# The mixture-of-experts phase rebuilt: router product turned round, a two-bit threshold search, ranks by matmul, normalisation on ScalarE

## The edit

The function is rewritten; these are its parts:

- Router: the router weights, padded with zeros to 32 columns, are the stationary operand and x moves, 512 tokens at a time, with four chunks in four column groups of the array. The logits come out with experts on partitions, ScalarE adds the bias, and they are transposed. This happens in two rounds of four chunks, each with its own softmax. 5 expert tiles, not 12, are computed before the search.
- Search: 15 steps, each tries three candidates (three counts, one matmul of three columns), and 16 expert matmuls are placed in a step.
- Ties: the equality mask is transposed by matmul and its running count is a product with triangular and all-ones bfloat16 matrices. The gates are two sets of products that add up in PSUM.
- 27 of the 32 tiles are scheduled for copying ahead of the gates; the last ones are computed beside the last stage.
- Last stage: VectorE scales and adds the residual of 12 tiles in one instruction, ScalarE scales and GpSimd adds the other 20; the normalisation of all 32 moves from VectorE to ScalarE.

```diff
-    EARLY = 3 * NT // 8
-    BITS = 30
+    ROUND = 4
+    EARLY = 5
+    STEPS = 15
+    PER_STEP = 16
...
 # TensorE, router
-                for r in range(R):
-                    for k in range(KT):
-                        last = pe.matmul(psL[chunk % 2][:, r, :], raw[:, chunk, k, r * P:(r + 1) * P], rw_sb[:, k, :],
+                for k in range(KT):
+                    for i in range(ROUND):
+                        last = pe.matmul(psL[HD * i:HD * (i + 1), :], rw_sb[:, k, :], raw[:, ROUND * n + i, k, :],
+                                         start=(k == 0), stop=(k == KT - 1), tile_position=(0, HD * i))
...
+            z_tile(0)
+            logits(0)
+            z_tile(1)
+            by_token(0)
+            z_tile(2)
+            z_tile(3)
+            logits(1)
...
 # VectorE, search
-            for n in range(BITS):
+            for n in range(STEPS):
+                old, new = thr[n % 2], thr[(n + 1) % 2]
-                dve.tensor_tensor(cand[:, :], thr[:, :], bits[:, n:n + 1], ALU.bitwise_or).then_inc(cand_done, 1)
+                dve.tensor_scalar(cand[:, :], bits[:, 3 * n:3 * n + 3], old[:, 0:1], None, ALU.bitwise_or).then_inc(cand_done, 1)
-                dve.tensor_scalar(junk[:, :], ST[:, :], cand[:, :].bitcast(F32), None, ALU.is_ge, ALU.add,
-                                  accum_out=cnt[:, 0:1]).then_inc(cnt_done, 1)
+                for i in range(3):
+                    dve.tensor_scalar(junk[:, i, :], ST[:, :], cand[:, i:i + 1].bitcast(F32), None, ALU.is_ge, ALU.add,
+                                      accum_out=cnt[:, i:i + 1]).then_inc(cnt_done, 1)
...
-                dve.tensor_tensor(thr[:, :].bitcast(F32), thr[:, :].bitcast(F32), taken[:, :], ALU.max).then_inc(thr_done, 1)
+                dve.tensor_reduce(new[:, 0:1].bitcast(F32), old[:, :].bitcast(F32), AX.X, ALU.max).then_inc(thr_done, 1)
...
 # TensorE, after the search
+            for _ in range(12):
+                next(late, None)
+            for r in range(R):
+                last = pe.matmul(psT[:, r * P:(r + 1) * P], eq[:, r * P:(r + 1) * P], c.ident_b[:, :], start=True, stop=True)
...
+            for r in range(R):
+                for i in range(r + 1):
+                    last = pe.matmul(psL[:, r * P:(r + 1) * P], eqT[:, i, :], (upto if i == r else every)[:, :], start=(i == 0), stop=(i == r))
+            for _ in range(12):
+                next(late, None)
...
 # last stage: VectorE sums, ScalarE normalises
+                dve.scalar_tensor_tensor(out=z[:, t, :], in0=z[:, t, :], scalar=gates[:, t:t + 1], in1=raw[:, t // R, t % R, :],
+                                         op0=ALU.mult, op1=ALU.add).then_inc(sum_dve, 1)
-                        dve.tensor_scalar(z[:, t, :], z[:, t, :], mv[:, t, 0:1], rstd[:, t:t + 1],
-                                          ALU.subtract, ALU.mult).then_inc(y_norm, 1)
+                    act.activation(z[:, t, :], z[:, t, :], ACT.Identity, scale=rstd[:, t:t + 1], bias=shift[:, t:t + 1]).then_inc(y_norm, 1)
```

More of the change, by code:

```diff
@@ L1355, in moe_phase @@
     W = R * P
-    EARLY = 3 * NT // 8
-    EARLY_CHUNKS = EARLY // R + 1
-    BITS = 30
-    HALVES = [1 << n for n in range(W.bit_length() - 1)]
+    ROUND = 4
+    EARLY = 5
+    BY_DVE = 3
+    STEPS = 15
+    PER_STEP = 16
+    READY = EARLY + (6 + STEPS * PER_STEP + 12) // 12
+    AHEAD = EARLY + (6 + STEPS * PER_STEP + 24) // 12
     ctx = ExitStack()
@@ L1366, in sem, with bank @@
             return c.semaphore(f"m_{n}")
+        def bank(n, shape):
+            return ctx.enter_context(nc.psum_tensor(f"m_{n}", shape, F32))
         raw = sb("raw", [P, NC, KT, W])
         z = sb("z", [P, NT, H])
[L1370 removed]
+        w = [sb("w_hi", [P, KT, H], F32R), sb("w_lo", [P, KT, H], F32R)]
+        x_hi, x_lo = ([sb(f"x_{n}{i}", [P, KT, W], F32R) for i in (0, 1)] for n in ("hi", "lo"))
@@ L1376, in moe_phase @@
+        L = sb("L", [P, W])
+        lg, e = sb("lg", [P, R, ROUND, NE]), sb("e", [P, R, ROUND, NE])
+        row = sb("row", [P, 3, R, ROUND])
         probs = sb("probs", [P, R, NC, NE])
         ST = sb("ST", [P, W])
[L1378 to L1383, removed]
+        junk = sb("junk", [P, 3, W], BF16)
@@ L1384, in moe_phase @@
+        eq, eqT = sb("eq", [P, W], BF16), sb("eqT", [P, R, P], BF16)
+        above, equal = sb("above", [P, W]), sb("equal", [P, W])
+        thr = [sb(f"thr{i}", [P, 4], I32) for i in (0, 1)]
+        cand, bits = sb("cand", [P, 3], I32), sb("bits", [P, STEPS * 3], I32)
+        cnt, need = sb("cnt", [P, 5]), sb("need", [P, 1])
         gates = sb("gates", [P, NT])
         stats, mv = sb("stats", [P, NT, 6]), sb("mv", [P, NT, 2])
-        vare, rstd = sb("vare", [P, NT]), sb("rstd", [P, NT])
@@ new lines, in moe_phase @@
+        psL, psLT, psT = bank("psL", [P, W]), bank("psLT", [P, R, P]), bank("psT", [P, W])
+        psZ = [bank(f"psZ{i}", [P, H]) for i in range(3)]
+        psC, psG = bank("psC", [P, 4]), bank("psG", [P, R, NC])
+        pad_done, router_in, const_in = sem("pad_done"), sem("router_in"), sem("const_in")
+        eb_in = sem("eb_in")
+        w_in, w_hi_done, w_lo_done = sem("w_in"), sem("w_hi_done"), sem("w_lo_done")
+        raw_in = [sem(f"raw_in{i}") for i in range(NC)]
+        x_hi_done, x_lo_dve, x_lo_pool = sem("x_hi_done"), sem("x_lo_dve"), sem("x_lo_pool")
@@ new lines, in moe_phase @@
+        l_psum, l_done, lt_psum = sem("l_psum"), sem("l_done"), sem("lt_psum")
+        max_done, sub_done, exp_done, sum_done, inv_done, probs_done = (
+            sem(n) for n in ("max_done", "sub_done", "exp_done", "sum_done", "inv_done", "probs_done"))
+        t_psum, st_done, bits_done, upto_done = sem("t_psum"), sem("st_done"), sem("bits_done"), sem("upto_done")
+        z_psum, z_done, z_copied, z_biased = sem("z_psum"), sem("z_done"), sem("z_copied"), sem("z_biased")
+        cand_done, cnt_done, cnt_psum, taken_done, thr_done = (
+            sem(n) for n in ("cand_done", "cnt_done", "cnt_psum", "taken_done", "thr_done"))
@@ L1414, in moe_phase, with split_lo, wait_lo, of_pool @@
         block = ctx.enter_context(nc.Block())
[L1416 to L1423, removed]
-            else:
[L1425 to L1430, removed]
+        def split_lo(eng, chunk, done):
+            eng.wait_ge(x_hi_done, chunk + 1)
+            eng.tensor_tensor(x_lo[chunk % 2][:, :, :], raw[:, chunk, :, :], x_hi[chunk % 2][:, :, :].bitcast(F32), ALU.subtract).then_inc(done, 1)
+        def wait_lo(eng, chunk):
+            if chunk < BY_DVE:
+                eng.wait_ge(x_lo_dve, chunk + 1)
+            else:
+                eng.wait_ge(x_lo_pool, chunk + 1 - BY_DVE)
+        def of_pool(t):
+            return t % R < (3 if t // R % 2 == 0 else 2)
+        def pool_sums(t):
+            return sum(of_pool(i) for i in range(t))
         @block.sync
@@ new lines, in add, with rsqrt @@
+            def add(t):
+                if t % R == 0:
+                    pool.wait_ge(raw_in[t // R], 2 * 16)
+                pool.wait_ge(scaled, pool_sums(t) + 1)
+                pool.tensor_tensor(z[:, t, :], z[:, t, :], raw[:, t // R, t % R, :], ALU.add).then_inc(sum_pool, 1)
+            def rsqrt(q):
+                at = slice(q * R, (q + 1) * R)
+                pool.wait_ge(y_vare, q + 1)
+                pool.tensor_tensor(rstd[:, at], vare[:, at], c.neg_half[:, :].to_broadcast([P, R]), ALU.pow).then_inc(y_rstd, 1)
@@ new lines, in _ @@
+            for t in range(EARLY, AHEAD):
+                bias(t)
+                if t % R == R - 1 and BY_DVE <= t // R + 2 < NC:
+                    split_lo(pool, t // R + 2, x_lo_pool)
+            for q in range(NC):
+                for t in range(q * R, q * R + R):
+                    if of_pool(t):
+                        add(t)
+                    if t % R == 0 and q:
+                        rsqrt(q - 1)
+                    if t % R and q < 2 and AHEAD + 3 * q + t % R - 1 < NT:
+                        bias(AHEAD + 3 * q + t % R - 1)
@@ L1497, in _, with copy_z @@
             act.activation(w_flat[0], w_raw_flat, ACT.Copy).then_inc(w_hi_done, 1)
[L1498 to L1501, removed]
+            split_hi(1)
+            biased_logits(0)
+            exponential(0)
+            split_hi(2)
+            biased_logits(1)
+            exponential(1)
             act.wait_ge(t_psum, 1)
             act.activation(ST[:, :], psT[:, :], ACT.Copy).then_inc(st_done, 1)
-            split_hi(EARLY_CHUNKS)
-            for t in range(EARLY, NT):
+            def copy_z(t):
                 act.wait_ge(z_psum, t + 1)
@@ L1508, in _ @@
                     act.wait_ge(w_lo_done, 1)
-                act.activation(z[:, t, :], psZ[t % 2][:, :], ACT.Copy).then_inc(z_copied, 1)
-                if t % R == R - 1 and t // R + 2 < NC:
+                act.activation(z[:, t, :], psZ[t % 3][:, :], ACT.Copy).then_inc(z_copied, 1)
+            for t in range(EARLY, READY):
+                copy_z(t)
+                if t % R == R - 1 and BY_DVE <= t // R + 2 < NC:
```

(168 more changed lines are left out.)

222 lines of the change are left out of this document (93 added, 129 removed).

## What the kernel has to compute

```python
k = bs * C / NUM_EXPERTS                      # 4096 / 16 = 256 tokens for each expert
logits = xf @ router_w + router_b             # 4096 x 16
S = softmax(logits, axis=-1)
G, idx = top_k(S.T, k)                        # each expert takes its 256 highest tokens
out = einsum('ekh,hd->ekd', xf[idx], expert_w) + expert_b      # one weight for all experts
y[idx] += G[..., None] * out
x = layernorm(x + y)
```

## Where the time went without the edit

| what | value |
|---|---|
| time, median of 3 runs | 3760.0 us (3759.7 to 3761.07) |
| the profiled execution's own time, and its span | 3760.89 us, 3758.9 us |
| mean granted TensorE clock over the span | 0.943 |
| busy over the whole span | PE 90%, DVE 58%, ACT 37%, POOL 27% |
| expert phase: first load of x issued, end | 3489.4 us, 3758.9 us |
| stage between search and last stage (ties, gates) | 3683 to 3697 us |
| last of the eight 1 MB loads of x issued; median to landing | 3504.4 us, 14.2 us |
| page, L899, attention: products of 32 columns in four column groups, 128x512 moving | 3072 instructions of 504 ns mean, PE busy with them 331.9 us |

### Its profile

How to read it: one execution, slowest core, us unless ns; L and a number is a source line. 1 busy time by engine, 2 the same in 40 slices (tenths; PEclk the granted TensorE clock), 3 DMA queues, 4 the chain that set the end, 5 groups by cost and what they waited for, 6 DMA issues and landing times. The chain is left out here.

```text
span 3758.9 us, 50585 instructions
## 1 busy us (share of the span) xinstructions
PE 3388.9 (90%) x18956; PEld 2271.8 (60%) x18956; DVE 2195.6 (58%) x4225; ACT 1402.9 (37%) x2586; POOL 1019.0 (27%) x1470
## 2 busy tenths in 40 slices
PE   6999999999996999999999995988999999987772
PEld 4555555555543888888888884555555555543661
DVE  3555455455452657767658654655766666654258
ACT  2453443443432323323233222443544554443112
POOL 2121121121112213213123113433333333321035
PEclk9999999999998999999999997989999999998686
DMA  8345454444423212213214104554554453531322
GB/s 149 60 83 101 71 90 102 69 77 102 62 26 129 79 45 101 90 36 114 76 46 143 45 14 127 87 84 60 113 89 75 96 88 58 107 51 46 123 90 90
DMA packets 180900, 309.41 MB, mean 82 GB/s; under 512 B 16177, under 2 KB 66609, under 8 KB 174513
## 3 DMA queue, kind: packets, MB, share of 16 engines
q1 hardware_dynamic: 178608, 305.64, 37.4%
q10 hardware_dynamic: 2048, 0.53, 0.1%
HBM read 146.20 MB, written 58.72 MB: 55 GB/s over the span
## 5 line engine op out<-in xcount | busy, mean ns | idle before, releaser
L762 DVE TENSOR_REDUCE a_nmax<-a_s 128x1 f32<-128x512 f32 (+3 forms) x1536 | 806.8, 553 | 773.3 <-PE a_s L862 393.2
L721 ACT ACTIVATE a_PT<-a_st 128x512 f32<-128x512 f32 (+3 forms) x1536 | 701.5, 489 | 779.8 <-PE a_st L883 756.1
L883 PE MATMUL a_st<-a_q_stack,a_k_stack 97*128 97x512 f32 (+3 forms) x1536 | 551.5, 402 | 76.8 <-DMA a_q_stack<-a_nmax_T 67.8
L642 POOL TENSOR_SCALAR_AFFINE_SELECT a_PT<-a_PT 128x128 f32<-128x128 f32 x1024 | 308.7, 308 | 1052.0 <-ACT a_PT L721 1041.0
L859 PE MATMUL a_s<-a_k_stack,a_q_stack 96*128 96x512 f32 (+3 forms) x1536 | 548.0, 395 | 31.5 <-DVE a_nmax L762 27.2
L883 PEld LDWEIGHTS a_st<-a_q_stack,a_k_stack 97*128 97x128 f32 x1536 | 276.6, 197 | 298.1 <-issue 134.9
L859 PEld LDWEIGHTS a_s<-a_k_stack,a_q_stack 96*128 96x128 f32 x1536 | 295.0, 197 | 162.1 <-DVE a_nmax L762 70.4
L899 PE MATMUL a_O<-a_PT,a_V 128*32 128x512 f32 (+3 forms) x3072 | 331.9, 504 | 5.2 <-POOL a_PT L642 4.4
L899 PE MATMUL a_SUM<-a_PT,ones 128*32 128x512 f32 (+3 forms) x3072 | 319.9, 488 | 0.0
L814 PE MATMUL a_p<-a_x_hi,a_w_hi 128*128 128x512 f32 x768 | 246.4, 421 | 64.6 <-DVE a_x_lo L736 55.9
L1142 ACT ACTIVATE f_silu_gate<-f_gate 128x512 f32<-128x512 f32 x128 | 76.5, 597 | 477.3 <-PE f_up L1300 477.3
(11 more groups left out here) (170 smaller groups left out, 5401.4 us busy)
## 6 DMA issues: line engine op xcount, KB each, us to landing
a_q_stack<-a_hi SPq DMA_DIRECT2D x128, 256.0 KB, 5.8
a_k_stack<-a_hi SPq DMA_DIRECT2D x128, 256.0 KB, 5.8
a_w_raw<-in_wqkv SPq DMA_DIRECT2D x96, 256.0 KB, 3.9
a_q_stack<-a_lo SPq DMA_DIRECT2D x64, 256.0 KB, 7.1
a_k_stack<-a_lo SPq DMA_DIRECT2D x64, 256.0 KB, 7.3
s_x<-a_xn SPq DMA_DIRECT2D x64, 256.0 KB, 3.3
f_part_raw<-in_wg SPq DMA_DIRECT2D x16, 1024.0 KB, 4.9
f_part_raw<-in_wu SPq DMA_DIRECT2D x16, 1024.0 KB, 4.9
```

Source lines behind the costliest of these rows:

```text
L642: pool.affine_select(out=diag, in_=diag, compare_op=ALU.is_ge, fill=0.0, base=0, pattern=[[1, P]], channel_multiplier=-1).then_inc(cut_don ...
L721: act.activation(PT[:, u % 8, 0:width], st_bank[u % 2][:, 0:width], ACT.Exp).then_inc(exp_done, 1)
L762: dve.tensor_reduce(dst, s_bank[u % 2][:, 0:width], AX.X, ALU.max, negate=True).then_inc(max_done, 1)
L883: pe.matmul(st_bank[u % 2][:, 0:(h + 1) * HS - q0], KS[n % 2][0:97, kt // 4, j, kt % 4 * P:(kt % 4 + 1) * P], QS[n % 2][0:97, h, j, q0 - h ...
```

## Forecast, written ahead of the run

It took PE to bound the early stage, PE and VectorE waiting in turn the search, VectorE the last stage. Savings of 45, 30 and 10 us sum to 85 us, or 3675 us; likeliest 3680 us, range 3657 to 3706 us.

## Timing with the edit

Faster: a run takes 2.7% less time than it did.

| | before | after |
|---|---|---|
| median | 3759.85 us (3758.48 to 3761.07, 4 runs) | 3657.03 us (3655.81 to 3660.88, 4 runs) |
| ratio | | 0.9728, 95% interval 0.9712 to 0.9745 |
| the profiled execution's time, its span | 3760.89, 3758.9 us | 3658.19, 3656.5 us |
| mean granted clock over the span | 0.943 | 0.955 |

The kernel is 102.8 us faster. The median lies 0.03 us inside the lower end of the stated range, and its four runs lie on both sides of that end.

A forecast was written before the change was run, and what follows sets the result against it.

The forecast's parts named there:

- The router product: Early stage: 34.4 us become 64 instructions of 512 columns, four column groups beside each other, some 8 us: 26 us less.
- The early tiles: Early stage: seven expert tiles leave it at about 2.9 us each, so 20 us go, to come back later.
- The start of the search: End of the early stage: the search begins near 3543 us, not 3588 us, 45 us saved.
- The search: Search between PE and VectorE: PE sets a step at 4.2 to 4.5 us, 15 steps about 65 us, 30 us saved.
- The way to a slower kernel: Half clock, GpSimd delaying counts: search 117 us; column groups in turn, last stage gains nothing: about 3772 us; slower, chance 0.03.
- Ties and gates: After the search: prefix sum leaves VectorE, 24 expert products and twice the gate products on PE, about 14 us, as before.
- The last stage: End of the kernel: 21.3 us of normalisation leave VectorE; VectorE and GpSimd about 42 us each, stage 52 us, 10 us saved.

## Review

### Why the prediction was right or wrong

The kernel became 102.8 us faster, from 3759.85 to 3657.03 us, where 80 us were forecast, with 3657 us as the low end of the range; the four runs lie on both sides of that end, so that the median came out 0.03 us inside it is luck. Two causes make most of the gain. The router product no longer holds TensorE and its clock down: with the old orientation put back alone the early stage was 42.2 us longer. And two one-number operations in each search step no longer wait for GpSimd: with these alone changed in the kernel before, the search fell from 94.8 to 63.2 us. Of the 96.7 us gained inside the expert phase, 54.3 us come from the early stage (98.8 to 44.5 us) and 31.0 us from the search (94.8 to 63.8 us); ties and gates give 4.0 us and the last stage 7.4 us.

**The router product: right in its own time, too low in what it is worth.** It was put at 26 us less, the four column groups running beside each other. It took 9.0 us instead of 34.4 us. With the old orientation put back into the changed kernel the time was 42.5 us higher, because the old product then ran at a clock of 0.53 and 0.57 and took 50.3 us. With the four groups in turn instead of alternating it was 7.1 us higher, 0.275 us for an instruction instead of 0.112 us. So most of the gain is in the orientation (64 instructions of 512 columns instead of 256 of 16), and the smaller part in the groups. The Trainium skill, in TensorEngine Tiling (Array Packing), section Theoretical Speedup, gives up to 4 times for 32 columns; the runs show 2.5 times here.

**The early tiles: the term that was too small.** Seven tiles leave the stage, and the prediction priced them at 2.9 us each, the cost of 12 products in a search at full clock, 20 us in all. In the early stage of the kernel before, 12 tiles took 47.1 us of the chain that ended last, 3.9 us each. Four tiles taken out of that stage in the kernel before shortened it by 15.1 us, 3.8 us each, which confirms the price there. The reason is the old router product: the clock fell from 1.00 to 0.50 within or right behind six of its eight pieces, and came back only while expert products ran. So the tiles behind such a piece began at the lower level; the dearest took 5.40 us for its 12 products, at a clock of 0.50. In the changed kernel 12 products took 2.95 us at a clock of 1.00. At that price the 12 tiles would have been 35.4 us, 11.7 us less. This is the step that failed in the early stage: the prediction took the old router product at its busy time and the tiles at their price at full clock, and put at nothing what the one costs the other.

So the 54.3 us cannot be shared out cleanly between router and tiles. With the old product put back the stage was 86.7 us, only 12.1 us below the 98.8 us of the kernel before, though the seven tiles were gone. By the chains that ended last, the router's pieces went from 33.3 to 8.9 us, the expert products from 47.1 to 11.4 us (four tiles; the fifth is done during the wait for the loads), and the rest, loads and hand-overs, grew from 18.4 to 24.2 us.

**The start of the search: earlier than said.** 3543 us was forecast for it, and it began at 3528.2 us. About 9 us of the difference is the early stage being shorter than forecast, and 5.7 us an earlier start of the whole phase, which differs by up to 8 us between profiles and has nothing to do with the change.

**The search: the right size for the wrong reason, which is luck.** The prediction had the old search limited by VectorE and TensorE waiting for each other in turn, and the gain coming from 15 steps of two bits instead of 30 of one. Its numbers came out: a step of 4.25 us, 30 us saved against 31.0 measured. But with one bit a step again, and the rest of the changed kernel kept, the time was 3656.94 us, the same, and the search 61.8 us, even 2.0 us shorter than the 63.8 us with two bits. And in the kernel before, nothing changed but the form of two operations on one number, the time fell from 3760.02 to 3725.44 us and the search from 94.8 to 63.2 us. This is the cause of the search's gain: the old candidate and the old maximum, TENSOR_TENSOR with both operands in SBUF, waited for GpSimd's additions and subtractions to end. One took 3.79 us instead of 0.16 us beside a 4.55 us subtraction; the 60 of them lost 26.6 us together; and behind them TensorE idled and lost clock (0.88 over the search). With the candidate as TENSOR_SCALAR of one column and the maximum as TENSOR_REDUCE they took 0.215 and 0.157 us, TensorE was busy for 63.18 of 63.20 us, and the clock was 0.98. Whether two bits a step with the old forms would have gained as much, by hiding the waits behind 16 products, was not tried. The step of the prediction that failed is that it read the waits as a matter of round trips and did not look at the means of the smallest operations: 742 and 462 ns for one number a partition, beside 158 ns for another operation of the same size, say that something else holds them.

The Trainium skill has this rule in SBUF — State Buffer, section Who interferes with whom: a VectorE instruction with two SBUF inputs contends with a GpSimd instruction that reads SBUF, one with a single SBUF input outside the 2-port modes does not, a TENSOR_REDUCE never does on trn2, and a tensor_scalar may. This case's traces agree in every point that they can show: the long ones ended with GpSimd's instruction within 0.02 us, the maximum as TENSOR_REDUCE took 0.16 us in the midst of a 4.62 us subtraction, the counts (one input) kept their 743 to 747 ns in every kernel, and the TENSOR_SCALAR of three columns did wait, 2.13 us, where that of one column took 0.21 us.

**The way to a slower kernel: named half rightly.** The prediction's way to a slower kernel had GpSimd holding up VectorE's counts, a step of 7.8 us and a clock at half. GpSimd does hold VectorE up, but not in the counts. The 15 candidates of the changed kernel, each over three columns, took 15.0 us where the shortest took 0.23 us, and so lost 15.0 - 15 x 0.23 = 11.6 us; they cost little, since PE's 16 products of a step last 3.75 us and cover all but 3.8 us of it. The clock stayed at 1.00.

**Ties and gates: 4 us better than "as before".** 24 expert products and twice the gate products stand there, the forecast was about 14 us, and the stage still fell from 13.2 to 9.2 us, because the prefix sum on VectorE was long (10.71 of 13.2 us busy) and what replaced it fits beside the products: PE is now busy 8.82 of 9.2 us. This was read from the traces and not tried.

**The last stage: right in kind, the gain a little smaller.** 10 us were forecast and 7.4 us came. With the normalisation back on VectorE the stage took 68.9 instead of 55.3 us, 13.6 us more, and the kernel 16.4 us more. That is more than the 7.4 us gained, so the rest of the new last stage costs something: five tiles' products and biases now fall into it (GpSimd 6.7 us for the biases alone), and the additions with their scaling take VectorE 0.92 us each where a free one takes 0.74 us.

### What to carry to other kernels

Look at the mean and the median of the smallest operations of a loop between two engines, before counting its trips: an operation on one number that averages 0.7 us is waiting for something, and changing its form may be worth more than halving the loop. Beside a busy GpSimd, choose forms with one SBUF operand, and try the width too. A product with few moving columns is dear twice here: each instruction brings a weight load (the loads filled 26.16 of 26.20 us), and the clock fell with it, for itself in a long row and for its neighbours in short ones; turn it so that the small operand is stationary. And price work moved out of a stage at what it costs in that stage, at its clock, and look at what brought the clock down.

### What the runs showed of the hardware that was not expected

A TENSOR_SCALAR of int32 values over three columns waited for GpSimd's instruction to end (2.13 us), and the same over one column did not (0.21 us beside a 4.60 us instruction).

TensorE with hardly a gap (busy 26.16 of 26.20 us and 24.00 of 24.00 us), doing nothing but 128x16 products with a weight load each, was granted a clock of 0.53 and 0.57. It came back to 1.00 while expert products of 512 columns ran, between the two stretches and after the second. The same 256 instructions cost 34.4 us when they stood in pieces of 32 between such products, but then the clock fell behind most pieces and the expert products took 47.1 us instead of some 35 us (an estimate: 12 tiles at the 2.95 us that one took at a clock of 1.00). The Trainium skill, in TensorE: Matmul & The Clock Gate, section What's actually happening, says that the clock is set by how busy the array has been; in these two stretches the engine's rows show it working throughout, and the clock stayed near the lower level.

Products in four column groups alternating were 2.5 times, not four times, as fast as in turn (0.112 against 0.275 us for 512 columns).
